# An expert layer's activation: one tile per operation, or both feature tiles in one

**Trace summary.** One profiled execution on the slowest core, in us unless ns is written; L12 is line 12 of the kernel. 1 busy time (PEld: TensorE's weight loads), 2 busy tenths in 40 slices (PEclk: granted clock), 3 DMA queues, 4 the chain that ended last, 5 costly groups with the idle time before them and its releaser, 6 DMA issues. The chain is left out here.

```text
span 1700.2 us, 16571 instructions
## 1 busy us (share of the span) xinstructions
PE 1432.0 (84%) x5296; PEld 617.8 (36%) x5296; DVE 1366.9 (80%) x1819; ACT 1101.1 (65%) x1548; POOL 946.9 (56%) x611
## 2 busy tenths in 40 slices
PE   4899689768998898877999799877899879667887
PEld 1444244223443344422443334432344324222333
DVE  2775987979688996779969896697978989289983
ACT  3548864678657974558657786467765886366665
POOL 2133580586518754278625776148750976429847
PEclk9999999999999998989999999899999989778999
DMA  7010002010100101001020001001020000200000
GB/s 176 34 37 25 1 29 84 1 38 26 74 13 0 62 1 75 37 1 38 26 87 1 24 39 51 36 26 38 1 99 13 1 13 0 112 0 1 0 1 25
DMA packets 12583, 57.14 MB, mean 34 GB/s; under 512 B 1978, under 2 KB 2002, under 8 KB 8530
## 3 DMA queue, kind: packets, MB, share of 16 engines
q1 hardware_dynamic: 11682, 49.79, 8.0%
q0 software_dynamic: 816, 6.30, 1.7%
HBM read 53.98 MB, written 7.36 MB: 36 GB/s over the span
## 5 line engine op out<-in xcount | busy, mean ns | idle before, releaser
L751 POOL TENSOR_TENSOR gx<-gx,sy 128x1024 f32<-128x1024 f32 x120 | 288.5, 2404 | 56.1 <-DVE sy L2212 50.9
L892 ACT ACT_TABLE_LOAD x225 | 288.7, 1283 | 33.9 <-DVE g1p L1981 10.6
L775 POOL TENSOR_TENSOR gate<-gate,lin 128x512 f32<-128x512 f32 x112 | 143.3, 1291 | 231.5 <-DVE lin L2332 226.5
L1481 PE MATMUL psf<-g1p,h2w 128*128 128x512 f16 x768 | 177.4, 381 | 0.0
L1091 ACT ACTIVATE da<-delta,aneg 128x512 f32<-128x512 f32 x256 | 166.5, 710 | 7.4 <-POOL so L756 3.3
L2178 DVE TENSOR_TENSOR psu<-so,psu 128x1024 f32<-128x1024 f32 x128 | 156.6, 1223 | 10.3 <-PE psu L1598 8.8
L729 POOL TENSOR_TENSOR g2p<-tf,g2p 128x512 fp32r<-128x512 f32 x64 | 83.8, 1316 | 140.7 <-ACT g2p L982 140.7
L2195 DVE TENSOR_TENSOR_SCAN st<-da,carry,psu 128x512 f32<-128x512 f32 x128 | 156.7, 1266 | 1.7
L2195 DVE TENSOR_TENSOR_SCAN st<-da,psu 128x512 f32<-128x512 f32 x128 | 149.1, 1206 | 5.5 <-ACT carry L1106 3.6
L780 POOL TENSOR_TENSOR ap<-gate,ap 128x512 f16<-128x512 f32 x116 | 137.5, 1197 | 26.6 <-ACT ap L1187 26.6
L2212 DVE TENSOR_TENSOR sy<-st,psu 128x1024 f32<-128x1024 f32 x99 | 120.4, 1216 | 11.1 <-issue 8.4
(11 more groups left out here) (347 smaller groups left out, 3010.6 us busy)
## 6 DMA issues: line engine op xcount, KB each, us to landing
mw<-in_mlp_w SPq DMA_DIRECT2D x6, 2048.0 KB, 8.0
wf<-in_wf SPq DMA_DIRECT2D x7, 1024.0 KB, 6.2
mw<-in_mlp_w SPq DMA_DIRECT2D x6, 1024.0 KB, 10.1
xn<-in_x SPq DMA_DIRECT2D x8, 512.0 KB, 5.5
xr<-in_x SPq DMA_DIRECT2D x8, 512.0 KB, 3.6
out<-outc SPq DMA_DIRECT2D x8, 512.0 KB, 3.5
spill<-kept SPq DMA_DIRECT2D x3, 1030.0 KB, 4.0
back<-spill SPq DMA_DIRECT2D x3, 1030.0 KB, 4.9
```

The lines of the kernel that those rows point to most:

```text
L751: pool.tensor_tensor(out, chunk(gx, c), sy[:, n % 2], ALU.add).then_inc(y_acc.sem, 1)
L775: pool.tensor_tensor(gate[:, r % NG], gate[:, r % NG], lin_at(b, r)[:], ALU.mult)\
L892: act.preload_act_table_set(name)
L1481: last = pe.matmul(banks[m], w[:, t, cols], src[:, half, t], start=(t == 0 and half == 0), stop=(t == KF - 1 and half == 1))
```

**Timings so far.**

| what | value |
|---|---|
| time, median of 3 | 1700.67 us (1700.05 to 1700.88) |
| the profiled execution | 1701.96 us, span 1700.2 us |
| PE busy | 1432.0 us (84%), 5296 matmuls |
| DVE busy | 1366.9 us (80%), 1819 instructions |
| ACT busy | 1101.1 us (65%), 1548 instructions |
| POOL busy | 946.9 us (56%), 611 instructions |
| POOL product gate*lin, line 775 | x112 to `lin` tiles, mean 1291 ns |
| POOL low part, line 780 | x116, mean 1197 ns |
| ACT silu, line 1179 | x128, mean 622 ns |
| ACT high part, line 1187 | x116, mean 621 ns |
| ACT silu from PSUM with bias and scale in the feed-forward net, line 936 | mean 682 ns |

**Computes.**

```python
normed = (xf * lax.rsqrt(rms + EPS) * norm_weight).astype(bfloat16)
...
p1 = einsum('bsh,eoh->bseo', nf, mlp1_weight) + mlp1_bias
g = minimum(p1[..., 0::2], 7.0)
lin = clip(p1[..., 1::2], -7.0, 7.0)
act = g * sigmoid(1.702 * g) * (lin + 1.0)
p2 = einsum('bsei,ehi->bseh', act, mlp2_weight) + mlp2_bias
combined = einsum('bseh,bse->bsh', p2, combine)
out = (xc + combined.astype(bfloat16)).astype(x.dtype)
```

**Modification.** Every expert operation on DVE, POOL and the high part on ACT now takes both feature tiles (128x1024). ACT reads the gate from PSUM and adds the bias (times 1.702) itself, one operation per feature tile; the upper limit moves behind the silu, as a minimum in DVE's multiplication with the routing weight. DVE's clip remains for the linear side alone, and its bias plus one comes from an additional matmul per feature tile (bias rows times a one-hot column, broadcast). Gate and linear side have a PSUM pair of banks each (`psy` and `psg`; in the last row both use `psy` in turns). The buffers are 3 gate, 2 linear and 3 high/low pairs of double width, for 6, 4 and 5 of single width. In the tail the residual's load is issued ahead of the last expert weights' load. All written-out orders are new (one of them is shown, in part).

```diff
-NG, NL, NA = 6, 4, 5
...
+NG, NL, NA = 3, 2, 3
+GATE_MAX = ALPHA * LIMIT / (1.0 + math.exp(-ALPHA * LIMIT))
...
-        mbias = sb("mbias", [P, E, 2, KD], F32)
-        lin_lo = sb("lin_lo", [P, E, KD], F32)
-        lin_hi = sb("lin_hi", [P, E, KD], F32)
-        lin_one = sb("lin_one", [P, E, KD], F32)
+        mgate = sb("mgate", [P, E, KD], F32)
+        bias16 = sb("bias16", [P, P], BF16)
+        biassel = sb("biassel", [P, E, KD], BF16)
...
-        gate = r1("gate", 0, [P, NG, N], F32)
-        lin = [r1(f"lin_{i}", 12288 + 2048 * i, [P, N], F32) for i in range(2)] + \
-            [r2("lin_2", 16384, [P, N], F32), r2("lin_3", 0, [P, N], F32)]
-        lin2_z = r1("lin2_z", 16384, [P, N], F32)
+        gate = r1("gate", 0, [P, NG, KD, N], F32)
+        lin = [r1("lin_0", 12288, [P, KD, N], F32), r2("lin_1", 0, [P, KD, N], F32)]
         sum16 = r1("sum16", 20480, [P, KD, N], BF16)
         gate1 = r1("gate1", 31840, [P, KD, N], F32)
         cs = [r1("cs_0", 24672, [P, N], BF16), r1("cs_1", 18432, [P, N], BF16)]
-        ap2 = [r1(f"ap2_{i}", 25696 + 2048 * i, [P, 2, N], F16) for i in range(3)] + \
-            [r2(f"ap2_{i}", 2048 * (i - 2), [P, 2, N], F16) for i in range(3, NA)]
+        ahi = [r1("ahi_0", 25696, [P, KD, N], F16), r1("ahi_1", 29792, [P, KD, N], F16),
+               r2("ahi_2", 16384, [P, KD, N], F16)]
+        alo = [r1("alo_0", 27744, [P, KD, N], F16), r2("alo_1", 4096, [P, KD, N], F16),
+               r1("alo_2", 22528, [P, KD, N], F16)]
...
+        def freed(b, x, depth):
+            if x % E >= depth:
+                return x - depth + 1
+            return E if tail(b) and x >= E else 0
+        def lin_pair(b):
+            return psy if tail(b) else psg
...
-            def expert_product(b, r):
-                pool.wait_ge(sg_done.sem, sg_done.at(b, r + 1))
-                pool.wait_ge(scaled.sem, scaled.at(b, r + 1))
-                pool.tensor_tensor(gate[:, r % NG], gate[:, r % NG], lin_at(b, r)[:], ALU.mult)\
-                    .then_inc(af_done.sem, 1)
-            def expert_low(b, r):
-                pool.wait_ge(ahi_done.sem, ahi_done.at(b, r + 1))
-                pool.tensor_tensor(ap2_at(b, r)[:, 1], gate[:, r % NG], ap2_at(b, r)[:, 0], ALU.subtract)\
+            def expert_product(b, x):
+                pool.wait_ge(lin_done.sem, lin_done.at(b, x + 1))
+                pool.wait_ge(scaled.sem, scaled.at(b, x + 1))
+                pool.tensor_tensor(gate_at(x), gate_at(x), lin_at(b, x)[:], ALU.mult).then_inc(af_done.sem, 1)
+            def expert_low(b, x):
+                if x == 2 and not tail(b):
+                    pool.wait_ge(kept_out.sem, kept_out.at(b, 1))
+                pool.wait_ge(ahi_done.sem, ahi_done.at(b, x + 1))
+                pool.tensor_tensor(low_at(x)[:], gate_at(x), high_at(b, x)[:], ALU.subtract)\
                     .then_inc(alo_done.sem, 1)
...
-            def expert_silu(b, r):
+            def expert_silu(b, x):
                 table(SILU_SET)
-                act.wait_ge(gmin_done.sem, gmin_done.at(b, r + 1))
-                act.activation(gate[:, r % NG], gate[:, r % NG], ACT.Silu, scale=ALPHA)\
-                    .then_inc(sg_done.sem, 1)
-            def expert_high(b, r):
-                act.wait_ge(af_done.sem, af_done.at(b, r + 1))
-                if r >= NA:
-                    act.wait_ge(p2_mm.sem, p2_mm.at(b, r - NA + 1))
-                act.activation(ap2_at(b, r)[:, 0], gate[:, r % NG], ACT.Copy).then_inc(ahi_done.sem, 1)
+                act.wait_ge(gate_up.sem, gate_up.at(b, x + 1))
+                if freed(b, x, NG):
+                    act.wait_ge(alo_done.sem, alo_done.at(b, freed(b, x, NG)))
+                for t in range(KD):
+                    last = act.activation(gate_at(x)[:, t], psy[:, t], ACT.Silu, scale=ALPHA,
+                                          bias=mgate[:, x % E, t:t + 1])
+                last.then_inc(sg_done.sem, 1)
+            def expert_high(b, x):
+                act.wait_ge(af_done.sem, af_done.at(b, x + 1))
+                if freed(b, x, NA):
+                    act.wait_ge(p2_mm.sem, p2_mm.at(b, freed(b, x, NA)))
+                act.activation(high_at(b, x)[:], gate_at(x), ACT.Copy).then_inc(ahi_done.sem, 1)
...
-            def expert_up(b, r):
-                c, q = divmod(r, NQ)
-                e, t = divmod(q, KD)
-                bank = up_bank(b, r)
-                if tail(b):
-                    if r == 0:
+            def expert_up(b, x, half):
+                c, e = divmod(x, E)
+                if half == 1:
+                    bank = lin_pair(b)
+                    if tail(b):
+                        pe.wait_ge(sg_done.sem, sg_done.at(b, x + 1))
+                    elif e == 0:
+                        if c == 0:
+                            pe.wait_ge(kv_masked.sem, kv_masked.at(b + 1, 1))
+                        pe.wait_ge(cs_done.sem, cs_done.at(b, c + 1))
+                    else:
+                        pe.wait_ge(lin_done.sem, lin_done.at(b, x))
+                    if x == 0:
+                        pe.wait_ge(bias_done, 2)
+                else:
+                    bank = psy
+                    if e == 0 and tail(b):
                         pe.wait_ge(mw_z_in, 32)
-                    if q == 0:
                         pe.wait_ge(nf_done.sem, nf_done.at(b, c + 1))
                         pe.wait_ge(f1_done.sem, f1_done.at(b, c * KF))
-                elif q == 0:
-                    pe.wait_ge(mw_in.sem, mw_in.at(b, 2 * (c + 1)))
-                    pe.wait_ge(f1_done.sem, f1_done.at(b, (c + 1) * KF))
-                elif q == 1:
-                    if c == 0:
-                        pe.wait_ge(kv_masked.sem, kv_masked.at(b + 1, 1))
-                    pe.wait_ge(cs_done.sem, cs_done.at(b, c + 1))
-                else:
-                    pe.wait_ge(lin_done.sem, lin_done.at(b, r - 1))
-                w, x = mw1_z if tail(b) else mw1, nf_of(b, c)
-                for half in range(2):
+                    elif e == 0:
+                        pe.wait_ge(mw_in.sem, mw_in.at(b, 2 * (c + 1)))
+                        pe.wait_ge(f1_done.sem, f1_done.at(b, (c + 1) * KF))
                     if tail(b):
-                        pe.wait_ge(*((gmin_done.sem, gmin_done.at(b, r)) if half == 0 else
-                                     (lin_done.sem, lin_done.at(b, r))))
+                        pe.wait_ge(lin_done.sem, lin_done.at(b, x))
+                    elif e > 0:
+                        pe.wait_ge(sg_done.sem, sg_done.at(b, x))
+                w, rows = mw1_z if tail(b) else mw1, nf_of(b, c)
+                for t in range(KD):
                     for kk in range(KD):
-                        last = pe.matmul(bank[:, half], w[:, e, kk, half, t * P:(t + 1) * P], x[:, kk],
-                                         start=(kk == 0), stop=(kk == KD - 1))
-                last.then_inc(p1_mm.sem, 1)
-            def expert_down(b, r):
-                c, q = divmod(r, NQ)
-                e, t = divmod(q, KD)
+                        last = pe.matmul(bank[:, t], w[:, e, kk, half, t * P:(t + 1) * P], rows[:, kk],
+                                         start=(kk == 0), stop=(half == 0 and kk == KD - 1))
+                    if half == 1:
+                        last = pe.matmul(bank[:, t], bias16[:], biassel[:, e, t:t + 1].broadcast_to([P, N]),
+                                         start=False, stop=True)
+                last.then_inc((gate_up, lin_up)[half].sem, 1)
+            def expert_down(b, x):
+                c, e = divmod(x, E)
                 out, w = down_bank(b), mw2_z if tail(b) else mw2
-                if q == 0:
+                if e == 0:
                     if tail(b):
                         pe.wait_ge(block_done.sem, block_done.at(b, c))
@@ -1741,185 +1720,186 @@
                         pe.wait_ge(le_step.sem, le_step.at(b, LE_STEPS + LE_PARTS))
                     for h in range(KD):
                         pe.matmul(out[:, h], b2s[:, h * P:(h + 1) * P], cs[c][:], start=True, stop=False)
-                pe.wait_ge(alo_done.sem, alo_done.at(b, r + 1))
+                pe.wait_ge(alo_done.sem, alo_done.at(b, x + 1))
                 for h in range(KD):
-                    for part in range(2):
-                        last = pe.matmul(out[:, h], w[:, e, t, h * P:(h + 1) * P], ap2_at(b, r)[:, part],
-                                         start=False, stop=(q == NQ - 1 and part == 1))
+                    for t in range(KD):
+                        for act_part in (high_at(b, x), low_at(x)):
+                            last = pe.matmul(out[:, h], w[:, e, t, h * P:(h + 1) * P], act_part[:, t],
+                                             start=False, stop=(e == E - 1 and t == KD - 1 and act_part is low_at(x)))
                 last.then_inc(p2_mm.sem, 1)
+            def bias_turn():
+                pe.wait_ge(dve_const, DVE_CONST)
```

(110 more changed lines are left out.)

840 lines of the change are left out of this document (377 added, 463 removed).

**Effect.** Run time went down by 1.0%.

| | before | after |
|---|---|---|
| time, median | 1700.78 us (1700.05 to 1701.72, 4 runs) | 1685.52 us (1676.21 to 1689.71, 4 runs) |
| ratio | | 0.9895, 95% interval 0.9873 to 0.9917 |
| span of the profiled execution | 1700.2 us | 1688.0 us |

The kernel became 1.05% faster, and the 15.3 us between the medians are about half of the 33 us that were forecast. The profiled execution is the slowest of the changed kernel's four (1689.7 us), so its trace shows a gain of 12.2 us.

The account below looks back on a forecast made before the run. The prediction held that no single engine sets the pace: DVE is full first, then POOL, with PE at about 16 of 20 us. Terms 30 + 15 - 12 = 33 us gave 1668 us, between 1632 and 1705.

Parts of the forecast that it names:

- 30 us for the turns: Six expert parts inside the turns: DVE relief counts 30 us, POOL and PE becoming the limit after some 5 us.
- the relief of DVE in the last row's first expert part: Closing row, first part: DVE is the limit with the scan beside it, so its relief gains 13 us.
- the coarser pipeline's longer drain at the end of a part: Closing row, second part: the double-width chain of product, high and low drains about 3 us later.
- 12 us against, for PE's added products: Stretches following a full PE: 12 us lost to added products, 34 us of PE work in all, otherwise mostly hidden.
- That POOL would become the limit in the turns: Six parts inside the turns: POOL, at 40 us a part, and PE take over as limit after some 5 us.
- 2 us for the last row's second part: Closing row, second part: a gain of 2 us, with the double-width chain draining about 3 us later.
- The rival, slower by 30 us: PE limits across stage borders, POOL and GPSIMD-free PE wait 2 us more per part: near 1730 us; slower, chance 0.17.

**Why the prediction was right in direction and too high in size.**

The time fell, and 1685.5 us lay within 1632 to 1705 us, but the largest term of the sum, 30 us for the turns, measured about 2 us (0 to 8 over several executions), and a term of 8.5 us that had nothing to do with DVE was left out.

Some terms for what follows. Each of the four rows has two expert parts, so there are 8; parts 1, 3, 5 and 7 are the first parts of a row, 7 and 8 belong to the last row. A part's "sum" is DVE's read of its finished second product, its last step; its "stretch" is the time from POOL's first product of gate and linear side to the sum. Each tested kernel was timed beside the kernel before, and "us more" or "less" than the changed kernel is reckoned from the two ratios; it is uncertain by 4 to 5 us.

**The main cause of the measured gain** is the last row. From the sum of part 6 to the sum of part 7 the changed kernel took 208.7 us instead of 230.1, 21.4 us less. It was 4.5 us behind ahead of that and lost another 4.7 us behind it. Two things of nearly the same size make most of the 21.4 us.

The first is the swap of two loads. In the kernel before, the last residual (512 KB) was issued behind 4 MB of weights for the tail and landed 12.2 us after its issue; in the changed kernel it goes first and lands in 3.7 us. The load, and POOL's rows around it (start, duration, operation, idle before and its releaser), before:

```profile
xr<-in_x SPq DMA_DIRECT2D x1, 512.0 KB, 12.2
...
1468.70 2.35 POOL L763 TENSOR_TENSOR gx<-gx,so 128x1024 f32<-128x1024 f32 x1 [2.70 <-ACT so L993]
1481.00 2.34 POOL L769 TENSOR_TENSOR x<-gx,xr 128x1024 f32<-128x1024 f32 x1 [9.96 <-DMA xr<-in_x]
```

and after:

```profile
xr<-in_x SPq DMA_DIRECT2D x1, 512.0 KB, 3.7
...
1469.47 2.35 POOL L763 TENSOR_TENSOR gx<-gx,so 128x1024 f32<-128x1024 f32 x1 [2.69 <-ACT so L978]
1473.21 2.34 POOL L769 TENSOR_TENSOR x<-gx,xr 128x1024 f32<-128x1024 f32 x1 [1.39 <-DMA xr<-in_x]
```

The wait shrinks from 9.96 to 1.39 us. It stands where the last row's second half of x is completed, and the whole core waits for that, as the window of the wait before the change shows (length, busy PE, PEld, DVE, ACT, POOL, granted clock, DMA share, GB/s):

```profile
1471.00:1481.00 10.00, 1.71 (x3) 0.14 (x1) 0.00 (x0) 1.32 (x2) 0.04 (x1) 0.50 0.92 387
```

So the wait passes to the end: with the two loads alone put back in their old order the kernel took 1695.3 us (ratio 0.9945 instead of 0.9895). The swap is worth 8.5 us, give or take 4, of the 17.9 us that the ratio makes. The Trainium skill says of such transfers (DMA: Bandwidth & Descriptors, Queues, rings and completion order) that "on each SDMA engine descriptors are consumed in ring order"; the 12.2 and 3.7 us agree with that. The description of the change named the swap; the prediction looked only at the experts.

The second is the relief of DVE in the last row's first expert part, which the prediction put at 13 us. DVE was full there and is not any more. Windows of the expert stretches (columns as above) before (first part, second part, last row's first):

```profile
307.10:356.70 49.60, 38.49 (x145) 14.46 (x145) 39.23 (x56) 30.64 (x46) 40.52 (x33) 0.97 0.00 0
499.50:554.40 54.90, 48.27 (x180) 20.09 (x178) 49.04 (x63) 42.97 (x61) 44.22 (x34) 1.00 0.00 0
...
1517.80:1596.20 78.40, 55.74 (x169) 18.60 (x167) 77.84 (x84) 57.11 (x83) 74.18 (x48) 0.85 0.00 1
```

and after (the third line is a first part at a lower clock):

```profile
317.60:364.10 46.50, 38.45 (x163) 15.90 (x162) 26.05 (x26) 24.97 (x30) 38.61 (x17) 1.00 0.00 0
507.10:559.90 52.80, 49.25 (x192) 20.95 (x191) 38.30 (x36) 43.07 (x51) 41.14 (x18) 1.00 0.00 0
718.70:769.80 51.10, 43.45 (x163) 17.34 (x162) 27.24 (x26) 25.01 (x30) 39.14 (x17) 0.87 0.00 1
...
1511.70:1579.30 67.60, 50.80 (x176) 19.54 (x177) 62.70 (x54) 57.87 (x73) 66.83 (x30) 0.92 0.00 0
```

DVE's 77.8 of 78.4 us became 62.7 of 67.6. From the residual's addition to the sum of this part it takes 106.1 us instead of 115.2, 9.1 us less, though the first product comes 1.7 us later. That DVE's time counts there was tested from the other side: with each clip of the last row executed twice, 19.5 us of work, the kernel took 1710.5 us. POOL's busy time fell too, from 74.2 to 66.8 us, some 3 us of it by the merged operations. It looks like the full engine now and is not the limit: with 12.6 us of its work in this part taken away, the sums of parts 6 and 7 stayed 208.7 us apart. Whether the 9.1 us could have come without the merging on POOL no run shows. The remaining 3.7 us of the 21.4 lie ahead of the residual, in the feed-forward stage; no run isolates them.

**The step that failed: 30 us for the six parts inside the turns**, reckoned as some 5 us of relief in each before POOL and PE take over as the limit. The prediction read DVE as full there from one window, 19.7 of 20 us. Over the whole stretches before the change DVE was busy 39.2 of 49.6 us and 49.0 of 54.9, so it was not full, and its 16 us less in a part could not pass to the end. Measured, the six stretches are 10.0 us shorter in all (303.0 for 313.0 us; with all first parts at 46.5 us and all second parts at 52.8 us it would be 15), and 9.3 us of that is lost before they begin. In each part POOL's first product comes later behind the routing weights: 6.4 for 4.3 us in first parts, 21.8 for 20.8 in second parts. From part 5, before and after:

```profile
1117.48 0.63 ACT L1179 ACTIVATE gate<-gate 128x512 f32<-128x512 f32 x1
1118.22 0.75 DVE L2332 SCALAR_TENSOR_TENSOR lin<-lin,lin_one,psf 128x512 f32<-128x512 f32 x1
...
1119.12 1.27 POOL L775 TENSOR_TENSOR gate<-gate,lin 128x512 f32<-128x512 f32 x1 [28.43 <-DVE lin L2332]
```

```profile
1121.82 0.38 PE L1705 MATMUL psu<-biassel,bias 128*128 128x512 bf16 x1
1122.03 0.59 PE L1702 MATMUL psu<-nf,mw 128*128 128x512 bf16 x2
1122.46 0.38 PE L1705 MATMUL psu<-biassel,bias 128*128 128x512 bf16 x1
...
1123.05 1.26 ACT L1167 ACTIVATE gate<-psy,mgate 128x512 f32<-128x512 f32 x2
...
1124.40 1.22 DVE L2304 SCALAR_TENSOR_TENSOR gate<-gate,psf 128x1024 f32<-128x1024 f32 x1 [0.64 <-ACT gate L1167]
1125.54 1.22 DVE L2298 TENSOR_SCALAR lin<-psu 128x1024 f32<-128x1024 f32 x1
```

Before, POOL started 1.6 us after the silu; after, it started 3.8 us after it, at 1126.8, behind two silus and two double operations of DVE. So the prediction had seen the coarser pipeline's longer drain at the end of a part but not its longer fill at each start. Part of this fill is the written order and not the width: the linear product was complete at 1122.8 us, but its clip is written behind the weighting, which waits for the silus, and the clip is what ends last.

And the stretches themselves could not shrink by more, because other chains lay right under DVE's. In a second part PE is busy 49.3 of 52.8 us (48.3 of 54.9 before). In a first part the state-space head runs through the experts' start. The chain of waits of the changed kernel in part 5 (start, duration, engine and line):

```profile
1123.05 1.26 ACT gate L1167 x2
1124.31 1.41 ACT so L1045 x2
...
1125.77 1.98 PE psf L1545 x4
...
1129.05 1.72 PE psf L1545 x4
...
1131.84 1.86 PE psf L1558 x4
...
1133.72 0.77 DVE psf L2129
...
1137.45 1.40 DVE delta L2137
...
1141.37 2.36 POOL gate L775
...
1167.18 4.18 POOL alo L782 x2
```

It goes through the head's affine step, its projections and its softplus (lines 1045, 1545, 1558, 2129, 2137), and only from 1140 on through the experts. From the first silu to the head's multiplication by delta it takes 14.4 us after and 15.0 before: over a quarter of the 50.3 us from the first silu to the sum, which a cheaper clip did not shorten. Behind it no single engine holds the rest. With 128 us of POOL's low parts taken away the kernel took 1675.1 us, 8 us less; without the bias products 1690.4 us, no gain; with both 1669.2 us, 16 us less; with POOL's and ScalarE's operations behind the weighting back at one tile each 1688.6 us, no gain. That is the picture of near ties: what is taken from one engine gives a few microseconds and then another chain ends last, while what is added shows almost whole: each clip of the turns executed twice, 58.6 us more of DVE, took 1728.3 us, 45 us more. How the remainder of a first part's 46.5 us divides between the head's chain, the in-order queues and the buffers was not settled.

**12 us against, for PE's added products**: not borne out as a cost of their own. PE's busy time rose by 14.5 us instead of 34, and without these products alone the kernel was no faster. But they come next in line: once POOL was relieved, leaving them out gave another 8 us (ratio 0.9799 for 0.9846). That POOL would become the limit in the turns, which the prediction also held, was half right: relieving it shortened a first part from 46.5 to 43.8 us and a second part not at all.

**2 us for the last row's second part**: the sign was wrong. From the sum of part 7 to that of part 8 it took 93.7 us instead of 90.7. PE is busy throughout this stretch, 52.1 of 52.1 us (47.6 of 47.6 before), so DVE's relief is worth nothing there and the added products cost: with POOL relieved the stretch is 50.7 us with them and 48.8 without. Another 1.7 us went behind the last sum, where PE did 12 matmuls instead of 8.

**The rival, slower by 30 us** through PE at the borders of stages and a coarser pipeline: half of its mechanism was there. The later first products cost 9.3 us in the turns, and PE's added products cost some 2 us in the one stretch that PE fills.

**What the change did right and the prediction did not price:** it put the routing weight on the gate, behind the silu, so that DVE need not wait for the linear product to do it. With the weight back on the linear side, all operations the same in number and size, the kernel took 1701.5 us, the time of before. Some of these 17 us may be due to written orders that do not suit that variant.

**The new opening** reached the first expert part 6.6 us later (267.9 for 261.3 us). With the old orders put back there the first sum came 6.3 us earlier, yet the time was 1687.5 us, not told apart from 1685.5.

**What to carry to other kernels.**

Where a diff changes much arithmetic and one line of load order, price the load too: a small transfer issued behind a large one, with a stage that starts on it, was worth as much here (8.5 us) as halving VectorE's expert work in a stage that it filled (9.1 us). Judge whether an engine is full by the window of the whole stage and not by its densest 20 us, and even then test it: POOL was busy 66.8 of 67.6 us and was not the limit. Where no engine is full, the next chain soon ends the gain. And when operations are merged into larger ones, count the fill of the pipeline at every start as well as the drain.

**What the runs showed of the hardware that was not expected.**

- Merging two 128x512 operations into one of 128x1024 saved on every engine: DVE with PSUM 2 times 739 ns to 1217, POOL's product 2 times 1291 ns to 2410 and its low part 2 times 1197 to 2195 ns, ACT's copy to float16 2 times 621 to 1054 ns. DVE gained 18% (its scalar also changed from one per partition to a constant), POOL 7 to 8%, ACT 15%.
- DVE's clip with two bounds per partition took 800 ns for 128x512, with one bias and one constant 744 ns.
- In the last row's first part the granted clock of PE differed from kernel to kernel: 0.85 before, 0.92 after, 0.90 with the old order of the two loads, 0.78 with the clip executed twice, where 19.5 us of added work on another engine cost 24 us. That the clock is the reason for the excess is not shown.
- 41 table loads more, 53 us of ACT's time, did not show: the scan stages, where ACT has most of the new ones, kept their length (from the sum of part 1 to the next affine step on ACT 102.8 us before and 103.5 after). A load took 1283 ns, as the Trainium skill states (ScalarE: Activation LUTs, What ACT_TABLE_LOAD costs); the drain of about 1380 ns that it adds to each was not there: in the changed kernel a load at 1121.75 was followed by the silu at 1123.05 us.
